# Four expert chunks per turn, one at the stage's end, and a shorter search step in an attention and mixture-of-experts kernel

**Profile.** The page is one execution under the profiler, slowest core; times in us unless marked ns, Lnnn a source line. Parts: engine busy times, 40 slices in busy tenths (PEclk is TensorE's granted clock), DMA queues, the critical chain, the costliest instruction groups (busy, mean ns, idle before and its releaser), DMA issues. The chain is left out here.

```text
span 2275.3 us, 32819 instructions
## 1 busy us (share of the span) xinstructions
PE 1940.4 (85%) x9330; PEld 1552.6 (68%) x9330; DVE 1368.2 (60%) x3720; ACT 1042.7 (46%) x2461; POOL 676.6 (30%) x1040
## 2 busy tenths in 40 slices
PE   5664579998899978998899978999899887999898
PEld 4553466777677765776777766777677765776777
DVE  4799945442888855441888873442688884444211
ACT  1475624442565543441556552443355653444111
POOL 0345413330243312430233431332033330342022
PEclk9878689999999989999999988999999997999899
DMA  2222211101233202110232301110122301110164
GB/s 95 90 87 99 73 41 45 35 28 36 77 109 99 75 10 79 35 35 12 77 102 98 105 13 65 41 35 7 65 93 98 114 27 62 40 35 21 40 203 158
DMA packets 75828, 151.08 MB, mean 66 GB/s; under 512 B 9328, under 2 KB 36720, under 8 KB 75696
## 3 DMA queue, kind: packets, MB, share of 16 engines
q1 hardware_dynamic: 65328, 139.04, 18.6%
q10 hardware_dynamic: 10368, 10.49, 1.4%
HBM read 134.16 MB, written 15.34 MB: 66 GB/s over the span
## 5 line engine op out<-in xcount | busy, mean ns | idle before, releaser
L722 POOL TENSOR_SCALAR r_True<-R_True,tau_True 128x256 f32<-128x256 f32 x432 | 197.6, 476 | 324.1 <-DVE tau_True L1009 324.1
L399 PE MATMUL bank<-tT_hi,wgu 128*128 128x512 f32 x800 | 286.1, 418 | 6.1 <-DMA wgu<-wgu_split 4.5
L982 DVE BATCH_NORM_STATS2 bn_True<-r_True 128x6 f32<-128x512 f32 x432 | 271.6, 693 | 10.9 <-ACT r_True L871 10.1
L382 POOL TENSOR_TENSOR act_g<-act_g,cwB 128x512 f32<-128x512 f32 x88 | 111.9, 1272 | 459.2 <-ACT act_g L417 459.2
L1194 POOL TENSOR_SCALAR prob_rest<-prob_rest,rinv_rest 128x128 f32<-128x128 f32 x192 | 135.8, 724 | 321.8 <-DVE rinv_rest L1361 321.8
L871 ACT ACTIVATE r_True<-R_True,neg_tau_True 128x256 f32<-128x256 f32 x432 | 180.0, 501 | 105.3 <-DVE tau_True L1009 105.3
L760 PE MATMUL bank<-fold_G,wT_True 128*128 128x256 f32 x768 | 174.8, 381 | 17.0 <-ACT R_True L860 17.0
L409 PE MATMUL bank<-wd,hidden 128*128 128x256 f32 x800 | 186.9, 379 | 1.2 <-DVE hidden L425 1.2
L399 PEld LDWEIGHTS bank<-tT_hi,wgu 128*128 128x128 f32 x800 | 152.5, 191 | 42.9 <-DMA wgu<-wgu_split 4.9
L760 PEld LDWEIGHTS bank<-fold_G,wT_True 128*128 128x128 f32 x768 | 144.7, 190 | 42.9 <-ACT R_True L860 22.2
L409 PEld LDWEIGHTS bank<-wd,hidden 128*128 128x128 f32 x800 | 151.9, 190 | 22.9 <-issue 1.6
(11 more groups left out here) (302 smaller groups left out, 4073.9 us busy)
## 6 DMA issues: line engine op xcount, KB each, us to landing
wgu<-wgu_split SPq DMA_DIRECT2D x100, 512.0 KB, 3.4
wqkv_rest<-in_wqkv SPq DMA_DIRECT2D x48, 384.0 KB, 3.1
wgu_split<-parts SPq DMA_DIRECT2D x25, 512.0 KB, 2.8
wd<-in_wd SPq DMA_DIRECT2D x100, 128.0 KB, 3.5
cwB<-cw_dram SPq DMA_DIRECT2D x32, 256.0 KB, 4.0
whole<-in_wgu SPq DMA_DIRECT2D x25, 256.0 KB, 3.3
wqkv_first<-in_wqkv SPq DMA_DIRECT2D x16, 384.0 KB, 3.0
wo_rest<-in_wo ACTq DMA_DIRECT2D x3, 2048.0 KB, 10.7
```

The source lines that it names most:

```text
L382: pool.tensor_tensor(self.act_g[:, n % 2, :], self.act_g[:, n % 2, :], self.cwB[:, n % BUFS, :], ALU.mult).then_inc(m.weighted_ready, 1)
L399: last = pe.matmul(self.ps[bank[which]][:, :], self.wgu[:, n % BUFS, w, which, c, :], t[:, c, :], start=(i == 0), stop=(i == len(terms) - 1))
L722: last = pool.tensor_scalar(r[:, i, j, e, :], R[:, pair[i], j, e, :], BIG, tau[:, i, 2 * j + e:2 * j + e + 1], ALU.min, ALU.max)
L982: dve.bn_stats(bn[:, k % 2, i, j, :], r[:, i, j, :, :].rearrange("p e n -> p n e")).then_inc(m.stats_done, 1)
```

**Old kernel.**

- median time, 3 runs: 2277.17 us
- profiled execution, own time: 2277.09 us
- its span in the profile: 2275.3 us
- TensorE matmul busy: 1940.4 us (85%)
- VectorE busy: 1368.2 us (60%)
- ScalarE busy: 1042.7 us (46%)
- GpSimd busy: 676.6 us (30%)
- mean granted TensorE clock: 0.94

**Task.**

```python
def entmax15(x):
    x = (x - jnp.max(x, -1, keepdims=True)) / 2.0
    ...                      # tau_star: the threshold at which the squares sum to one
    return jnp.square(jnp.clip(x - tau_star, 0.0, None))

for _ in range(3):
    scores = jnp.einsum('bhsd,hnd->bhsn', xi, K) * beta
    w = entmax15(scores)
    xi = jnp.einsum('bhsn,hnd->bhsd', w, V)
out = xi.transpose(0, 2, 1, 3).reshape(B, S, H * hd) @ Wo.T
...
g = jnp.einsum('td,eid->eti', t, eg_w)
u = jnp.einsum('td,eid->eti', t, eu_w)
hh = jax.nn.silu(g) * u
routed = jnp.einsum('eti,edi,te->td', hh, ed_w, cw)
```

**Modification.** The slots per turn go from five to four, so that 24 chunks fill the six turns, and the 25th is placed in the end of the stage, between the transposes and the projections of the last pair. Projections write to the banks that held scores (0 and 1) instead of 2 and 3, and each tile's projection waits for its own weights only. In the last two search steps the correction term is formed from one reciprocal of step times mean instead of from two reciprocals, and the step that is kept is the one that moves the threshold; this is five short VectorE operations fewer per turn.

```diff
@@ -27,9 +27,10 @@
 FINAL_ACT = 2 * DUOS - FINAL_DUOS
 EVALS = 4
 NEWTON = 2
-SLOTS = 5
-SMALL_OPS = 54
+SLOTS = 4
+SMALL_OPS = 49
 BIG = 3e38
+TINY = 1e-30
 
 H, HD = 16, 128
 RMS_EPS = 1e-6
@@ -678,7 +679,7 @@
         tau = tile("tau", [P, 2, MH])
         bn = tile("bn", [P, 2, 2, DUOS, 6])
         s2 = tile("s2", [P, 2, 2, MH])
-        sq, den, num, step, inv, u, w, z = (tile(n, [P, 2, MH]) for n in ("sq", "den", "num", "step", "inv", "u_m", "w_m", "z_m"))
+        sq, den, num, step, u, w, z = (tile(n, [P, 2, MH]) for n in ("sq", "den", "num", "step", "u_m", "w_m", "z_m"))
         ident = consts[0]
 
 
@@ -726,7 +727,6 @@
 
             for s in range(STEPS):
                 for pair in PAIRS:
-                    chunk(slot(s, pair, 0) - 1)
                     chunk(slot(s, pair, 0))
                     for k in range(1, EVALS):
                         sweep(pair, k, s, 0)
@@ -735,6 +735,7 @@
                         sweep(pair, k, s, 1)
                         if k < EVALS - 1:
                             chunk(slot(s, pair, k))
+            chunk(CH - 1)
             pool_n.check()
 
         @block.tensor
@@ -774,8 +775,6 @@
                             pe.wait_ge(m.hT_ready, b * TB + TB)
                             if beside:
                                 pe.wait_ge(m.cwT_ready, b)
-                        elif s == STEPS - 1 and t == 2 and u < 4:
-                            pe.wait_ge(m.x_ready, b * TB + 2)
                         else:
                             pe.wait_ge(m.wT_ready, b * (NS * 4) + (4 * n + u // 2 - 1))
                     for c in range(NC):
@@ -784,10 +783,15 @@
                         last.then_inc(m.rT_done, 1)
 
             def project(t):
-                pe.wait_ge(m.wT_ready, b * (NS * 4) + (4 * nth(STEPS - 1, t - t % 2 + 1) + 4))
+                if t < 2:
+                    pe.wait_ge(m.R_ready, b * (NS * 4) + (NS * 4 + 2))
+                else:
+                    pe.wait_ge(m.x_ready, b * TB + (t - 1))
                 for u in range(MH):
+                    if u % 2 == 0:
+                        pe.wait_ge(m.wT_ready, b * (NS * 4) + (4 * nth(STEPS - 1, t) + u // 2 + 1))
                     for c in range(NC):
-                        last = pe.matmul(ps[2 + t % 2][:, 0:D], wT[:, t, u, c, :], fold["O"][:, u, c, :],
+                        last = pe.matmul(ps[t % 2][:, 0:D], wT[:, t, u, c, :], fold["O"][:, u, c, :],
                                          start=(u == 0 and c == 0), stop=(u == MH - 1 and c == NC - 1))
                 last.then_inc(m.out_done, 1)
 
@@ -841,14 +845,13 @@
                         down(slot(s, pair, k) - 1)
                         if k < EVALS - 1:
                             up(slot(s, pair, k + 1))
-                    down(slot(s, pair, EVALS) - 1)
-                    up(slot(s, pair, EVALS))
-            if beside:
-                down(STEPS * 2 * SLOTS - 1)
-            for t in PAIRS[1]:
-                transpose_r(t, STEPS - 1)
-            for t in PAIRS[1]:
-                project(t)
+            transpose_r(PAIRS[1][0], STEPS - 1)
+            down(CH - 2)
+            up(CH - 1)
+            transpose_r(PAIRS[1][1], STEPS - 1)
+            project(PAIRS[1][0])
+            down(CH - 1)
+            project(PAIRS[1][1])
 
         @block.scalar
         def _(act):
@@ -1026,49 +1029,39 @@
 
                 mean, q = second_moment(pair, k)
                 before = bn[:, 1 - k % 2, :, :, :].rearrange("p i j (e q) -> p i (j e) q", e=2)[:, :, :, 1]
+                dve.scalar_tensor_tensor(w[:, :, :], step[:, :, :], TINY, mean, ALU.add, ALU.mult).then_inc(m.small_done, 1)
+                w_at = small_n.more()
                 dve.scalar_tensor_tensor(z[:, :, :], mean, 2.0, before, ALU.mult, ALU.add).then_inc(m.small_done, 1)
                 z_at = small_n.more()
-                dve.tensor_tensor(w[:, :, :], step[:, :, :], mean, ALU.mult).then_inc(m.small_done, 1)
-                w_at = small_n.more()
                 dve.tensor_tensor(u[:, :, :], s2[:, 1 - k % 2, :, :], q, ALU.subtract).then_inc(m.small_done, 1)
                 small_n.more()
+                dve.wait_ge(m.small_done, small_n.value(b, w_at))
+                dve.reciprocal(w[:, :, :], w[:, :, :]).then_inc(m.small_done, 1)
+                w_at = small_n.more()
                 dve.wait_ge(m.small_done, small_n.value(b, z_at))
                 dve.tensor_tensor(z[:, :, :], z[:, :, :], step[:, :, :], ALU.mult).then_inc(m.small_done, 1)
                 z_at = small_n.more()
                 dve.wait_ge(m.small_done, small_n.value(b, w_at))
-                dve.tensor_tensor(w[:, :, :], w[:, :, :], w[:, :, :], ALU.mult).then_inc(m.small_done, 1)
-                w_at = small_n.more()
+                dve.scalar_tensor_tensor(num[:, :, :], q, -1.0, w[:, :, :], ALU.add, ALU.mult).then_inc(m.small_done, 1)
+                num_at = small_n.more()
                 dve.wait_ge(m.small_done, small_n.value(b, z_at))
                 dve.scalar_tensor_tensor(u[:, :, :], u[:, :, :], -1.5, z[:, :, :], ALU.mult, ALU.add).then_inc(m.small_done, 1)
                 u_at = small_n.more()
-                dve.wait_ge(m.small_done, small_n.value(b, w_at))
-                dve.tensor_scalar(w[:, :, :], w[:, :, :], 1e-30, None, ALU.max).then_inc(m.small_done, 1)
+                dve.wait_ge(m.small_done, small_n.value(b, num_at))
+                dve.tensor_tensor(w[:, :, :], num[:, :, :], w[:, :, :], ALU.mult).then_inc(m.small_done, 1)
                 w_at = small_n.more()
-                dve.wait_ge(m.small_done, small_n.value(b, w_at))
-                dve.reciprocal(w[:, :, :], w[:, :, :]).then_inc(m.small_done, 1)
-                w_at = small_n.more()
-                dve.wait_ge(m.small_done, small_n.value(b, u_at))
-                dve.scalar_tensor_tensor(u[:, :, :], q, -1.0, u[:, :, :], ALU.add, ALU.mult).then_inc(m.small_done, 1)
-                small_n.more()
-                dve.reciprocal(inv[:, :, :], mean).then_inc(m.small_done, 1)
-                inv_at = small_n.more()
-                dve.wait_ge(m.small_done, small_n.value(b, w_at + 1))
+                dve.wait_ge(m.small_done, small_n.value(b, max(u_at, w_at)))
                 dve.tensor_tensor(z[:, :, :], w[:, :, :], u[:, :, :], ALU.mult).then_inc(m.small_done, 1)
-                z_at = small_n.more()
-                dve.wait_ge(m.small_done, small_n.value(b, inv_at))
-                dve.scalar_tensor_tensor(num[:, :, :], q, -1.0, inv[:, :, :], ALU.add, ALU.mult).then_inc(m.small_done, 1)
-                num_at = small_n.more()
-                dve.wait_ge(m.small_done, small_n.value(b, z_at))
+                dve.wait_ge(m.small_done, small_n.value(b, small_n.more()))
                 dve.tensor_scalar(z[:, :, :], z[:, :, :], 1.0, 0.5, ALU.add, ALU.max).then_inc(m.small_done, 1)
                 dve.wait_ge(m.small_done, small_n.value(b, small_n.more()))
                 dve.reciprocal(z[:, :, :], z[:, :, :]).then_inc(m.small_done, 1)
                 dve.wait_ge(m.small_done, small_n.value(b, small_n.more()))
                 dve.scalar_tensor_tensor(den[:, :, :], z[:, :, :], 1.0, num[:, :, :], ALU.add, ALU.mult).then_inc(m.small_done, 1)
                 dve.wait_ge(m.small_done, small_n.value(b, small_n.more()))
-                if k + 1 < EVALS:
-                    dve.tensor_scalar(step[:, :, :], den[:, :, :], 0.25, None, ALU.mult).then_inc(m.small_done, 1)
-                    small_n.more()
-                move(pair, k, den[:, :, :], 0.25 / MN)
+                dve.scalar_tensor_tensor(step[:, :, :], den[:, :, :], 0.25, step[:, :, :], ALU.mult, ALU.mult).then_inc(m.small_done, 1)
+                dve.wait_ge(m.small_done, small_n.value(b, small_n.more()))
+                move(pair, k, step[:, :, :], 1.0 / MN)
 
             def update(pair, k):
                 if k < NEWTON:
@@ -1090,7 +1083,7 @@
             def output(pair):
                 for t in pair:
                     dve.wait_ge(m.out_done, b * TB + (t + 1))
-                    dve.tensor_tensor(x_all[:, b * TB + t, :], x_all[:, b * TB + t, :], ps[2 + t % 2][:, 0:D], ALU.add).then_inc(m.x_ready, 1)
+                    dve.tensor_tensor(x_all[:, b * TB + t, :], x_all[:, b * TB + t, :], ps[t % 2][:, 0:D], ALU.add).then_inc(m.x_ready, 1)
 
             for t in PAIRS[0]:
                 for half in range(2):
@@ -1140,9 +1132,11 @@
             dve.wait_ge(m.small_done, small_n.value(b, small_n.n))
             dve.nop(nofuse=True)
             final(PAIRS[1][0], STEPS - 1)
+            chunk(CH - 1)
+            output(PAIRS[1][:1])
             if beside:
                 experts.result(dve)
-            output(PAIRS[1])
+            output(PAIRS[1][1:])
             for tally in (act_n, pool_n, stats_n, small_n, max_n):
                 tally.check()
 
```

**After the run.** The edit cost 1.5% of the run time.

The changed kernel takes 2312.18 us (median of 4 runs, 2310.29 to 2312.57), the kernel before 2277.48 us (4 runs): a ratio of 1.0151, with a 95% interval of 1.0133 to 1.0168, or 35 us slower. The profiled execution took 2312.24 us and has a span of 2310.4 us. TensorE is busy 1955.8 us of it, VectorE 1359.6, and the mean granted clock of TensorE is 0.929 where it was 0.94.

A forecast was written before the change was run, and what follows sets the result against it. The prediction took turns one to five to be held by both TensorE and VectorE. Per stage -12 (these turns) + 15 (sixth turn) - 1 (tail) = +2 us; three stages give 6, so 2283 us, range 2262 to 2302.

The forecast's parts named there:

- The sixth turn: Last turn of each memory stage with experts: four chunks added, fourth gate product behind both projections, last threshold 15 us later.
- Turns one to five: Turns of each memory stage with experts: one chunk fewer gives back 2.4 us a turn, 12 in five turns.
- since VectorE follows closely, only a part comes back: Turns one to five: of about 5 us a turn taken from TensorE and 0.68 from VectorE, 2.4 comes back.
- The term: The -12 us a stage forecast for five turns with one chunk fewer each, 2.4 us a turn.
- The short step: Search steps with fewer short VectorE operations: buys nothing, dependent chain one link longer, step stays near 3.2 us.
- The end of the stage: Tail of each stage: last chunk fits mostly into TensorE's waits; clock and overlap may give 1 us back.
- The stage without experts: The memory stage with no experts beside it: changes by nothing that counts.
- The named way to the other side: Turns shrink to about 40 us, 18 a stage saved, sixth turn delayed at most 12: about 2259 us; no own chance.
- the main sum: Per stage with experts -12 + 15 - 1 = +2 us; three stages give 6 us, so 2283 us.

**Why the prediction was right about the sixth turn and wrong about the others.**

The main cause of the 35 us is the sixth turn of each memory stage with experts: 27.1 us from its first threshold to its last before, 40.6 after, three times 13.4 us, 40.3 in all. Turns one to five, which were to pay for it, lost another 3.0 us; the stage without experts gained 7.6 and the ends of the stages 0.6. Of the sixth turn's four new chunks one gate product stands between the two projections on TensorE and one behind both; VectorE waits 8.32 us for the fourth chunk before it can finish the sums of the last threshold. With the chunks alone put back to five a turn the kernel took 2275.04 us. With the projections moved behind the chunks on TensorE the kernel took 2302.33 us, and the last step of the sixth turn fell from 20.08 to 11.79 us; so this order is worth 8.2 of the turn's 13.4 us. What costs the other 5.2, with four chunks in the turn, is open.

- The sixth turn: the prediction followed TensorE's order to the fourth gate product and said that the last threshold comes 15 us later. The turn grew by 13.4. That step was right, its size nearly so. The fourth gate product ended 32 us behind the turn's first threshold (34 forecast), and the last threshold came 8.6 us behind it (9 forecast).
- Turns one to five: here the prediction failed. It said that each of them, one chunk lighter, gives back about 2.4 us, 12 a stage. They gave back nothing; they grew by 0.6 us a stage in two stages and by 1.8 in the first. The step was "since VectorE follows closely, only a part comes back", which took a share of the removed busy time as gain and did not ask where in the turn the removed work stood. It stood behind the fourth chunk, while VectorE finished the last step, and TensorE had nothing else there. Without it TensorE idled 4.17 us at the boundary, and its granted clock was 0.57 on average over the 8 us around the end of that gap, against 1.00 at the same place before. The term had nothing in it for the clock.
- How much is which: with idle products in that gap, whose results nobody reads, the clock stayed at 1.00, five turns took 213.8 us, and the kernel 2292.85 us, 19.3 less. So a chunk fewer, with the clock held up, was worth 4.8 to 5.8 us a stage (218.6 and 219.5 to 213.8; 5.8 to 6.4 against the kernel with the chunks put back), about half of the 12 forecast, and the half clock took 6.3 to 6.6 us back. The gain lay between the last threshold of a turn and the second of the next; the two steps behind that, 12.2 and 13.4 us long, were as long with four chunks as with five. Instead of -12 the term measured +1 on average, which is 39 us in three stages. The sixth turns came 5 us cheaper than forecast and the stage without experts 8, and the ends of the stages gave 2 us less back than forecast. Together this makes the 29 us between 2283 and 2312.
- The short step, said to buy nothing because the chain of dependent operations does not get shorter. Right. Alone it made the kernel 2277.41 us beside 2276.99. The 3.2 us given for such a step stand in no row that was shown; from its first short operation to the threshold it is 2.9 us, before (746.27 to 749.18) and after (740.91 to 743.85).
- The end of the stage, with the 25th chunk in TensorE's waits and 1 us given back: the chunk did fit, the 1 us did not come. From the last threshold to the next stage's first it took 282.0 and 282.3 us before and 282.1 and 282.0 after.
- The stage without experts "changes by nothing that counts": it ended 7.6 us earlier. Of these, 2.2 lie before the first threshold, where nothing was changed, and this stretch differs by 3.3 us between the traces at hand (79.9 to 83.2). Of the other 5.4, 3.2 lie in its turns, where the last step of the first four turns went from 12.0 to 12.2 us down to 10.8. The other 2.3 lie in its end, 279.2 us before and 276.9 after. This part goes with the new projections: with the short step alone the end took 279.2 us, with the chunks put back to five a turn 276.9.
- The named way to the other side, turns that shrink to VectorE's own 40 us, failed for the same reason as the main sum: the turns took 44.0 us on average.

**What to carry to other kernels.**

Before work is moved out of a loop, look where in the loop it stands: work that fills the gap in which one engine waits for another's last result costs little there (here about 1 us a turn for a chunk of an estimated 5 us on TensorE), and may be what keeps TensorE's clock up. Levelling the amount of work between turns is no aim in itself; what counts is what each engine's program order puts in front of the product that the slowest chain waits for next. And a shorter count of small operations is worth something only if it shortens the chain of dependent ones.

**What the runs showed of the hardware that was not expected.**

TensorE's clock makes a throughput loss out of a short gap. At the boundary behind turn four TensorE was idle for 4.17 us; the granted clock was 1.00 in 740 to 742, 0.64 in 742 to 744, 0.50 in 744 to 749, and 1.00 again in 750 to 752. At that level, 1.2 GHz, 16 transposes took 3.84 us (2.29 us in two groups of eight where the gap was filled). The gate product behind them began slowly too: 0.57 us from its first pass to its second and 0.43 to its third, where the one at 813.43 in the sixth turn, at a clock of 1.00, has 0.43 and 0.23. With the gap filled by discarded products, turns two to five were 1.4 to 2.0 us shorter each. The Trainium skill, page "TensorE: Matmul & The Clock Gate", section "What's actually happening", says that the throttled clock is the default and that activity releases it; the trace agrees: the clock is down behind the gap and back at 1.00 while TensorE works.

VectorE's short operations can stretch beside an operation of GpSimd. With the chunks put back to five a turn, in the stage without experts, GpSimd's cast and subtraction, which split the weights, lie across the search step:

```profile
147.69 0.61 POOL L460 CAST parts<-whole 128x512 fp32r<-128x512 f32 x1
...
147.75 0.58 DVE L995 TENSOR_TENSOR bn_False<-bn_False,neg_tau_False 128x8 f32<-128x8 f32 x1
...
148.37 0.18 DVE L997 TENSOR_TENSOR sq_False<-bn_False 128x16 f32<-128x16 f32 x1
148.39 1.29 POOL L462 TENSOR_TENSOR parts<-whole,parts 128x512 fp32r<-128x512 f32 x1
148.58 1.13 DVE L999 SCALAR_TENSOR_TENSOR s_False<-sq_False,bn_False 128x16 f32<-128x16 f32 x1
...
149.75 0.18 DVE L1031 SCALAR_TENSOR_TENSOR w_m_False<-step_False,bn_False 128x16 f32<-128x16 f32 x1
```

An operation that otherwise takes 0.18 us took 1.13 and ended with GpSimd's, and one of 0.17 us took 0.58 beside the cast. The same shows in the changed kernel's sixth turn, where the threshold write at 806.04 took 1.14 us beside GpSimd's weighting (805.87 to 807.15), the 1135 ns at the top of that row's range. With four weight parts a turn none falls on the chain of the last step, and the last step of a turn there takes 10.8 us instead of 12.2 to 12.3. The Trainium skill, page "SBUF — State Buffer", section "SBUF: two separate sides", says that on the engine side only the port pair shared by VectorE and GpSimd causes contention; these rows, in which VectorE's operation ends with GpSimd's, fit it. The two stretched operations add 1.36 us, about the whole difference (12.17 us in the turn shown, 10.8 in the changed kernel). That was read from the two traces and not tried by itself.
